# Turning rows and weight blocks in the slot where they landed, without a separate buffer

### What is the reference?

```python
h = jnp.maximum(_layernorm(x, axis=-1), 0.0)
for l in range(2):
    m_left = jnp.einsum('bsh,oh->bso', h, W_left[l])
    m_right = jnp.einsum('bsh,oh->bso', h, W_right[l])
    u_left = jnp.einsum('bih,bjh->bij', h, m_left) / temper
    u_right = jnp.einsum('bih,bjh->bij', h, m_right) / temper
    u = u_left * adj_tri + u_left * diag_mask + u_right * jnp.swapaxes(adj_tri, 1, 2)
    delta_exp_u = jnp.exp(u) * adj
    attention = delta_exp_u / (jnp.sum(delta_exp_u, axis=2, keepdims=True) + 1e-10)
    h_lin = jnp.einsum('bsh,oh->bso', h, W_lin[l]) + b_lin[l]
    ctx = jnp.matmul(attention, h_lin)
    h = jax.nn.relu(_layer_norm(ctx, ln_a[l], ln_b[l]))
return x + h
```

### What was edited?

VectorE turns rows and weight blocks in place, and the high and low parts are made from the slot. The waits that kept `turned` from being overwritten are gone. The loads into a slot now wait for the low part (`ht_split`, `w_split`) instead of the turn (`h_turned`, `w_turned`), and are issued at the steps TL and TL3 (W and WH) instead of TX (TW). The square in the last group gets a buffer `squares`. The diff, cut to its core:

```diff
--- before.py
+++ after.py
@@ -179,7 +179,7 @@
         rows = sb("rows", [P, 2, H], F32)
-        turned = sb("turned", [P, H], F32)
+        squares = sb("squares", [P, H], F32)
         side = sb("side", [P, 4, H], F32)
@@ -339,13 +339,13 @@
 
-        def turn_count(N, n):
-
-            return 4 * N + n - 4
-
         def split_count(N, n):
...
             return 5 * N + n - 5
+
+        def row_split(N, t):
+
+            return split_count(N, t + 1 if t < TILES - 1 else TILES + 1)
 
@@ -490,11 +490,11 @@
                                 if first >= 0:
-                                    sp.wait_ge(h_turned, turn_count(X, t - 3))
+                                    sp.wait_ge(ht_split, row_split(N, t))
                                 elif WEIGHT_STEPS[11 + t][0] == "V":
...
                                 else:
-                                    sp.wait_ge(w_turned, kind_count(first, WEIGHT_STEPS[11 + t]))
+                                    sp.wait_ge(w_split, kind_count(first, WEIGHT_STEPS[11 + t]))
                                 load_h(h0, X, t - 2)
@@ -507,8 +507,10 @@
                                 load_rows(G + 2, 0)
+                    if kind == "TL" or step == ("TL3", 1):
+                        t = step[1] if kind == "TL" else TILES - 1
                         if t < 2 or not norms and first + 2 < GROUPS:
-                            sp.wait_ge(h_turned, turn_count(N, t + 1))
+                            sp.wait_ge(ht_split, row_split(N, t))
                         if t < 2:
@@ -536,9 +538,9 @@
                         sp.dma_start(adj_t[N], mask[:, :, ADJ, :]).then_inc(adj_t_stored, 16)
-                    if kind in ("V", "TW"):
+                    if kind in ("V", "W", "WH"):
                         i = w_index(first, block_of(step))
-                        sp.wait_ge(v_split if kind == "V" else w_turned, kind_count(first, block_of(step)))
+                        sp.wait_ge(v_split if kind == "V" else w_split, kind_count(first, block_of(step)))
                         if next_block(i):
@@ -617,7 +619,8 @@
                         pool.wait_ge(w_hi, kind_count(first, step))
-                        nc.gpsimd.tensor_tensor(wt[:, mat, LO, :, at], turned[:].rearrange("p (c n) -> p c n", c=KC),
+                        stage = w_stage(w_index(first, step))[1]
+                        nc.gpsimd.tensor_tensor(wt[:, mat, LO, :, at], stage.rearrange("p (c n) -> p c n", c=KC),
                                                 wt[:, mat, HI, :, at].bitcast(F32), ALU.subtract).then_inc(w_split, 1)
@@ -774,26 +777,27 @@
                         t = step[1]
-                        act.wait_ge(h_turned, turn_count(N, t + 1))
+                        act.wait_ge(h_turned, 4 * G + t + 1)
                         if first >= 0:
...
                                 act.wait_ge(u_full, tile_count(G, TILES))
-                        nc.scalar.copy(ht_tile(t, HI), by_graph(turned[:])).then_inc(ht_hi, 1)
+                        nc.scalar.copy(ht_tile(t, HI), by_graph(rows[:, t % 2, :])).then_inc(ht_hi, 1)
                     elif kind == "T3":
                         t, half = TILES - 1, step[1]
-                        act.wait_ge(h_turned, turn_count(N, t + 1))
+                        act.wait_ge(h_turned, 4 * G + t + 1)
                         if half == 0:
...
                             act.wait_ge(m_full, M_JOBS * G + H_JOB + 2 * t + 2)
-                        nc.scalar.copy(ht_half(t, half, HI), by_graph(turned[:, half * HALF:(half + 1) * HALF])
+                        nc.scalar.copy(ht_half(t, half, HI), by_graph(rows[:, t % 2, half * HALF:(half + 1) * HALF])
                                        ).then_inc(ht_hi, 1)
...
                         act.wait_ge(w_turned, kind_count(first, block_of(step)))
+                        stage = w_stage(w_index(first, block_of(step)))[1]
                         nc.scalar.copy(wt[:, mat, HI, :, ob * P:(ob + 1) * P],
-                                       turned[:].rearrange("p (c n) -> p c n", c=KC)).then_inc(w_hi, 1)
+                                       stage.rearrange("p (c n) -> p c n", c=KC)).then_inc(w_hi, 1)
                     elif kind == "V":
@@ -868,16 +872,15 @@
                         dve.wait_ge(h_loaded[t % 2], h_count(N, t))
-                        wait_from(dve, ht_split, split_count(N, t))
-                        nc.vector.transpose(turned[:], rows[:, t % 2, :]).then_inc(h_turned, 1)
+                        nc.vector.transpose(rows[:, t % 2, :], rows[:, t % 2, :]).then_inc(h_turned, 1)
                     elif kind == "TL":
...
                         dve.wait_ge(ht_hi, split_count(N, t + 1))
-                        low_part(ht_tile(t, LO), by_graph(turned[:]), ht_tile(t, HI)).then_inc(ht_split, 1)
+                        low_part(ht_tile(t, LO), by_graph(rows[:, t % 2, :]), ht_tile(t, HI)).then_inc(ht_split, 1)
                     elif kind == "TL3":
...
                         dve.wait_ge(ht_hi, split_count(N, TILES + half))
-                        low_part(ht_half(t, half, LO), by_graph(turned[:, half * HALF:(half + 1) * HALF]),
+                        low_part(ht_half(t, half, LO), by_graph(rows[:, t % 2, half * HALF:(half + 1) * HALF]),
                                  ht_half(t, half, HI)).then_inc(ht_split, 1)
@@ -889,15 +892,14 @@
                         dve.wait_ge(w_loaded[slot], w_count(i))
-                        if first >= 0:
-                            dve.wait_ge(ht_split, split_count(N, TILES + 1))
-                        wait_from(dve, w_split, kind_count(first, block_of(step)) - 1)
-                        nc.vector.transpose(turned[:], stage).then_inc(w_turned, 1)
+                        nc.vector.transpose(stage, stage).then_inc(w_turned, 1)
                     elif kind == "WD":
...
                         dve.wait_ge(w_hi, kind_count(first, block_of(step)))
+                        dve.wait_ge(w_split, kind_count(first, block_of(step)) - 1)
                         at = slice(ob * P, (ob + 1) * P)
-                        low_part(wt[:, mat, LO, :, at], turned[:].rearrange("p (c n) -> p c n", c=KC),
+                        stage = w_stage(w_index(first, block_of(step)))[1]
+                        low_part(wt[:, mat, LO, :, at], stage.rearrange("p (c n) -> p c n", c=KC),
                                  wt[:, mat, HI, :, at]).then_inc(w_split, 1)
```

More of the change, by code:

```diff
@@ L837, in walk @@
                         act.wait_ge(c_moments, tile_count(G, t + 1))
-                        nc.scalar.activation(turned[:], result(part, t), ACT.Square, bias=mom[:, t, 0:1], scale=-1.0,
+                        nc.scalar.activation(squares[:], result(part, t), ACT.Square, bias=mom[:, t, 0:1], scale=-1.0,
                                              accum_out=mom[:, t, 1:2]).then_inc(c_square, 1)
```

### What does the profiler show before the change?

One profiled execution on the slowest core, in us unless ns is written; L12 is line 12 of the kernel. 1 busy time (PEld: TensorE's weight loads), 2 busy tenths in 40 slices (PEclk: granted clock), 3 DMA queues, 4 the chain that ended last, 5 costly groups with the idle time before them and its releaser, 6 DMA issues.

```text
span 2728.6 us, 40229 instructions
## 1 busy us (share of the span) xinstructions
PE 2701.4 (99%) x13900; PEld 2424.5 (89%) x13900; DVE 1639.2 (60%) x3386; ACT 714.8 (26%) x1178; POOL 174.9 (6%) x244
## 2 busy tenths in 40 slices
PE   8999999999999999999999999999999999999997
PEld 7999889998889998899888999889998899998897
DVE  5665566665566655666566565556565566555656
ACT  4233222333223232223331222112222122221222
POOL 5000000000000000000130000000000000000000
PEclk9999999999999999999999999999999999999999
DMA  7233322333223333234352222122221222222211
GB/s 191 66 84 93 88 77 70 80 85 94 79 70 82 78 96 86 64 77 101 72 126 70 52 63 63 52 69 52 63 63 56 67 57 56 63 65 62 64 46 60
DMA packets 561351, 204.80 MB, mean 75 GB/s; under 512 B 501664, under 2 KB 520096, under 8 KB 561312
## 3 DMA queue, kind: packets, MB, share of 16 engines
q1 hardware_dynamic: 543904, 200.09, 29.5%
q10 hardware_dynamic: 17408, 4.20, 1.0%
HBM read 123.99 MB, written 76.02 MB: 73 GB/s over the span
## 4 chain that ended last, share of the span: by engine, by line
PE 96%; DVE 2%; SPq 1%; ACT 1%; DMA 0%; issue 0%; POOL 0%; DVEq 0%; POOLq 0%
PE pm L647 56%; PE pm L718 29%; PE pu L706 7%; PE pc L741 4%; PE pu L741 1%; SPq L414 0%; DMA side<-in_x_dram 0%; DVE ht L860 0%; DVE xstats L1026 0%; DVE side L1013 0%; POOL wt L614 0%; DMA side<-in_L_gnn_W_right_dram 0%; POOL wt L620 0%; DVE turned L895 0%; DVE side L1003 0%
## 5 line engine op out<-in xcount | busy, mean ns | idle before, releaser
L647 PE MATMUL pm<-ht,wt 128*128 128x512 f32 (+1 forms) x6930 | 1605.0, 389 | 6.6 <-DVE ht L860 4.6
L647 PEld LDWEIGHTS pm<-ht,wt 128*128 128x128 f32 x6930 | 1288.7, 188 | 267.2 <-issue 3.6
L718 PE MATMUL pm<-wt,ht 128*128 128x384 f32 x4608 | 815.6, 334 | 1.5 <-DVE wt L860 1.5
L718 PEld LDWEIGHTS pm<-wt,ht 128*128 128x128 f32 x4608 | 797.3, 188 | 1.7 <-issue 1.7
L860 DVE TENSOR_TENSOR gt<-pm,gt 128x512 fp32r<-128x512 f32 x384 | 265.4, 691 | 697.7 <-ACT gt L807 694.8
L807 ACT CAST gt<-pm 128x512 fp32r<-128x512 f32 x384 | 224.8, 585 | 1092.7 <-PE pm L647 1091.9
L860 DVE TENSOR_TENSOR hl<-pm,hl 128x384 fp32r<-128x384 f32 x256 | 141.2, 552 | 187.8 <-ACT hl L812 186.2
L812 ACT CAST hl<-pm 128x384 fp32r<-128x384 f32 x256 | 122.9, 480 | 429.9 <-PE pm L718 429.8
L706 PEld LDWEIGHTS pu<-gt,ht 128*128 128x128 f32 x1536 | 210.8, 195 | 9.6
L706 PE MATMUL pu<-gt,ht 128*128 128x256 f32 x1536 | 214.3, 282 | 0.0
L607 POOL TENSOR_TENSOR col<-col,powers 128x1 f32<-128x1 f32 x128 | 71.8, 561 | 1944.5 <-DVE col L994 1890.2
(11 more groups left out here) (93 smaller groups left out, 958.4 us busy)
## 6 DMA issues: line engine op xcount, KB each, us to landing
side<-in_x_dram SPq DMA_DIRECT2D x126, 384.0 KB, 3.4
h_dram<-side SPq DMA_DIRECT2D x124, 384.0 KB, 2.4
rows<-h_dram SPq DMA_DIRECT2D x496, 96.0 KB, 3.0
out_dram<-side SPq DMA_DIRECT2D x62, 384.0 KB, 2.5
mask<-in_adj_dram SPq DMA_DIRECT2D x32, 128.0 KB, 2.5
ebd<-us ACTq DMA_DIRECT2D x64, 64.0 KB, 2.1
side<-in_L_gnn_W_right_dram SPq DMA_DIRECT2D x10, 384.0 KB, 4.3
side<-in_L_gnn_W_left_dram SPq DMA_DIRECT2D x8, 384.0 KB, 3.6
```

The lines of the kernel that those rows point to most:

```text
L647: last = nc.tensor.matmul(pm[:, k % M_BANKS, t0 * P:t1 * P], wt[:, lr, a, kc, oc * P:(oc + 1) * P], ht[:, kc, t0:t1, b, :], start=(kc == 0 ...
L718: last = nc.tensor.matmul(pm[:, j % M_BANKS, 0:HALF], ht[:, kc, t, a, :], wt[:, LIN, b, kc, half * HALF:(half + 1) * HALF], start=(n == 0) ...
```

### How fast was the old version?

| what | value |
|---|---|
| median time of 3 runs | 2732.27 us |
| profiled execution, its span | 2728.6 us |
| TensorE busy | 2701.4 us (99%) |
| VectorE busy | 1639.2 us (60%) |
| ScalarE busy | 714.8 us (26%) |
| longest sum of TensorE's waits, one group of matmuls (`pm`, L647, for the low part in `ht`) | 4.6 us, 3 times |
| turn of a tile (L872), x124 | 977 ns each |
| cast of half a tile, high part (L790), x62 | 539 ns each |
| low part (L860) of a tile / of half a tile | 0.95 / 0.56 us |
| adjacency loads in the first layer, 8 commands / mask load behind them | 4.03 / 0.40 us of SyncE |
| the two mask loads in the second layer | 0.59 and 0.57 us of SyncE |

### What was expected?

The prediction took TensorE, busy for 99% of the span, to bound the kernel. It summed 2732.3 + 56 (first-layer stalls) + 8 (second layer) to about 2796 us, range 2772 to 2812.

### Faster or slower?

Slower: a run takes 3.4% more time than it did.

The changed kernel took 2826.27 us (median of 4 runs, 2822.97 to 2829.31) beside 2731.82 us for the kernel before (median of 4 runs): 1.0344 times as long, 95% interval 1.033 to 1.0359. That is 94.5 us slower, outside the forecast range of 2772 to 2812 us. The profiled execution spans 2827.5 us against 2728.6 before.

The account below looks back on a forecast made before the run.

Parts of the forecast that it names:

- The sign and the path: Whole kernel: slower, chance 0.90; removed VectorE waits cost TensorE nothing, while later loads in SyncE's order leave TensorE idle.
- The stall in the first layer: Before the next group's first projection: TensorE idle about 3.7 us in each of 15 groups, 56 us.
- The chain from the low part of a group's first tile to the next projection: First layer: 16.8 us with adjacency and mask loads ahead of tile 3's load, against 13.06 us before.
- The stall in the second layer: Chain 13.5 us against 13.06: about 0.5 us in each of 16 groups, layer-changing one included, 8 us.
- The weight blocks and the turn in place: Weight turning at start and change of layers: moves by 2 to 3 us, buffers ahead of it, given nothing.

### Why was the prediction wrong?

**The main cause.** The changed kernel is slower because SyncE now issues nine adjacency commands ahead of the load of a group's fourth tile, so that tile reaches TensorE 3 to 4 us late in the first layer, and at each of these 15 stalls TensorE's granted clock falls to 0.50 for some microseconds. TensorE's waits for turned rows grew by 58 us over both layers and the low clock cost 37 us more, together about the 94.5 us that were measured. With those commands issued behind the load of the fourth tile, and nothing else moved, the kernel took 2735.2 us in place of 2826.3 (before: 2731.1).

**The sign and the path: right.** The prediction said that TensorE bounds the kernel, that removed waits of VectorE are worth nothing, and that later loads in SyncE's order would stall TensorE ahead of the first projection of a group. In the changed kernel's trace the path is just that. With late loads of rows alone, the turned rows still in a buffer of their own, the kernel took 2819.4 us.

**The stall in the first layer: right.** Forecast were 3.7 us in each of 15 groups, 56 us. The trace shows 52.6 us in 15 waits between 100 and 1400 us, 3.66 us in the group around 645 us. The chain from the low part of a group's first tile to the next projection was 16.8 us by the sum and 16.88 by the trace.

**The stall in the second layer: right in sum, not in its parts.** Forecast were 0.5 us in each of 16 groups, 8 us. Measured were 2.7 us in the group that changes layers, and 3.9 us in all groups behind it. That is 6.6 us. In the group that changes layers the load of the fourth tile (1444.97 us) is queued behind a load of weights (1444.49 us) that waited for GpSimd, whose work on the block before ended at 1444.48 us; the sum had only the mask loads there. That the total fits is in part luck.

**The step that failed: the sum took the stalls at their own length.** It read "about 3.7 us" of idle TensorE as 3.7 us of loss, and let the matmuls after it run at the pace of the trace before. They did not: from 645.8 to 649.0 us, right behind the stall, the granted clock was 0.50 and 8 matmuls fell in it, against 15 in a stretch of nearly the same length at clock 1.00, in the kernel whose stalls were filled with matmuls. The low stretches at the 16 stalls sum to 71.7 us, which costs 36 us, and over the execution the mean granted clock fell from 0.998 to 0.985, which is 37 us. With 14 matmuls of no use in each of the 15 stalls of the first layer the mean clock stayed at 0.996 and the kernel took 2793.9 us, 32.4 us less. 2732.3 + 64 is 2796 us, the forecast; the low clock is the term that it lacked, and it gave no reason for putting it at nothing; with 37 us for it the sum would be 2833, with 32 us 2828, against 2826 measured.

The trace of the kernel before could not show this term in its first layer, since it has no such stall there and its granted clock is 1.00 from 100 to 1440 us. The Trainium skill, "TensorE: Matmul & The Clock Gate", section "What's actually happening", says that the throttled state is the default and activity releases it; that the clock falls after a stall agrees with the stretches here, 0.50 behind 3.66 us of idle time. One stall of 2.9 us, with the adjacency loads moved, was followed by 1.00.

**The weight blocks and the turn in place: nearly right.** They were given nothing. The turn took 975 ns in place and 977 into a buffer, and before 100 us the waits of TensorE for `ht` and `gt` rose by under 1 us (3.6 and 2.5 us against 3.5 and 1.7). But over the first 25 us the granted clock was 0.93, against 1.00 before, which is 1.7 us more. Between the change as a whole (2826.3 us) and the late loads of rows alone (2819.4 us) lie 7 us; those were not traced to a cause.

### What carries over to other kernels?

A wait that releases a buffer later also moves everything that the issuing engine has in its order behind it; write down the order of its commands after the change, not only the one load that moved. A stall of TensorE is not priced by its length alone: look at the granted clock in the stretches right behind it. Here each stall of 2.7 to 4.0 us cost another 2.2 us on average. And a late load is often cured by the order of the commands: here one step moved on SyncE gave back 91 of 94.5 us.

### What was not expected of the hardware?

The clock did not follow the length of a stall alone. In the group that changes layers the changed kernel idled for 2.7 us and had a granted clock of 0.64 in the stretch behind it, while the kernel with the adjacency loads moved idled there for 2.9 us and had 1.00 in a stretch of the same length:

```profile
1453.20:1458.00 4.80, 4.76 (x14) 3.82 (x15) 4.66 (x14) 0.83 (x2) 1.23 (x2) 0.64 1.00 174
1367.50:1372.30 4.80, 4.80 (x21) 3.99 (x22) 4.66 (x14) 1.31 (x3) 1.30 (x2) 1.00 1.05 177
```

Near the start both the kernel before and the changed kernel idled for 2.0 us until 13.5 us; from 13.5 to 18 us the first had a granted clock of 1.00 and the second 0.62. In the kernel with late loads alone, a stall around 642 us was followed by 0.66, and the stretch after that by 0.87, where the changed kernel had 0.50 and then 1.00:

```profile
643.50:647.00 3.50, 3.50 (x11) 2.75 (x12) 3.40 (x11) 0.15 (x1) 0.00 (x0) 0.66 0.00 0
647.00:651.00 4.00, 4.00 (x17) 3.28 (x16) 3.30 (x10) 0.59 (x1) 1.10 (x2) 0.87 0.00 0
```

So the low stretch does not always begin when the stall ends. It was not of one length either: around 735 us, behind 3.56 us of idle time, the changed kernel still had 0.50 six microseconds after the restart.

```profile
735.20:741.20 6.00, 6.00 (x14) 4.74 (x15) 5.83 (x17) 0.13 (x1) 0.55 (x1) 0.50 0.00 0
```

The waits of 0.8 us at most in the second layer left the granted clock at 1.00, from 1480 to 2810 us.
